# Two attention layers on one core: evenly alternating score passes and key maxima split on GpSimd in layer one, a running mean by a scan in layer two

### What does this kernel compute?

```python
# layer 0: attention with a relative bias
scores = einsum('bhtd,bhsd->bhts', q, k) / sqrt(8) + rpe_bias
out = (softmax(scores) @ v) @ w_out + b_out
# layer 1: causal attention, shaped by three gains per head
attn = softmax(where(causal, scores, neg))
uniform = tril(ones((s, s)) / row[:, None])          # mean of the values up to this row
new_attn = resid_gain * attn + skip_gain * eye - centre_gain * uniform
out = (new_attn @ v) @ cproj_w
# both: x = x + s * silu(gate branch)
```

### What was edited?

In layer one the order of passes becomes A0 B5 A1 B6 A2 B7 A3 B0 A4 B1 A5 B2 A6 B3 A7 B4, where B5 to B7 belong to the step two back and B0 to B4 to the step one back. The last values products, the division and the output projection of a finished entry move to later places of the step (9, 10 and 14). From step 3 on, GpSimd splits the maxima, in place of VectorE; the sign that the split gave them now comes from rows of minus one in `ks`. In layer two, the mean of the values up to a row was a matmul of centred values (a copy by ScalarE) with a triangular matrix; now one matmul gives the centred values transposed, VectorE scans them along the tokens, multiplies by 1/(t+1) and adds.

```diff
-    def __init__(self, count):
+    def __init__(self, count, even):
         self.count = count
-        self.order = [("A", 0), ("A", 1), ("A", 2)]
+        if even:
+            self.order = []
+            for j in range(count):
+                d = (j - 3) % count
+                self.order += [("A", j, 0), ("B", d, 2 if j < 3 else 1)]
+            return
+        self.order = [("A", 0, 0), ("A", 1, 0), ("A", 2, 0)]
         for j in range(count - 3):
-            self.order += [("B", j), ("A", j + 3)]
-        self.order += [("B", j) for j in range(count - 3, count)]
+            self.order += [("B", j, 1), ("A", j + 3, 0)]
+        self.order += [("B", j, 1) for j in range(count - 3, count)]
...
-    U = Units(8 if layer == 0 else 6)
+    U = Units(8 if layer == 0 else 6, layer == 0)
...
-    PROJECT = 10 if layer else 11
+    PROJECT = 10 if layer else 14
...
+        def parts_gpsimd(pool, s):
+
+            m = mx[:, s.buf()].rearrange("p t h -> p h t")
+            nothing = onespad[:].rearrange("p a b -> p (a b)")[:, 8:8 + 2 * H].rearrange("p (h t) -> p h t", t=2)
+            n = 4 * s.n()
+            pool.wait_ge(used["A"], NU * (s.n() + 1))
+            pool.wait_ge(mt_full, s.n(-1) + 1)
+            nc.gpsimd.tensor_tensor(m3[:, 0], m, nothing, ALU.add).then_inc(max_parts, 1)
+            pool.wait_ge(max_parts, n + 1)
+            nc.gpsimd.tensor_tensor(mres[:], m, m3[:, 0], ALU.subtract).then_inc(max_parts, 1)
+            pool.wait_ge(max_parts, n + 2)
+            nc.gpsimd.tensor_tensor(m3[:, 1], mres[:], nothing, ALU.add).then_inc(max_parts, 1)
+            pool.wait_ge(max_parts, n + 3)
+            nc.gpsimd.tensor_tensor(m3[:, 2], mres[:], m3[:, 1], ALU.subtract).then_inc(max_parts, 1)
...
+                if layer == 0 and s.has() and s.k >= LOOP:
+                    parts_gpsimd(pool, s)
...
+                n = 2 * s.n(-2)
+                nc.vector.tensor_tensor_scan(cum[:], v.onesT[:], misc[:, T:2 * T], 0.0, ALU.mult, ALU.add).then_inc(e_evac, 1)
                 nc.vector.tensor_tensor(on[:], misc[:, 0:T], on[:], ALU.add).then_inc(e_evac, 1)
+                dve.wait_ge(e_evac, n + 2)
+                nc.vector.tensor_tensor(cum[:], cum[:], v.share, ALU.mult).then_inc(shaped, 1)
+                dve.wait_ge(shaped, n + 1)
+                nc.vector.tensor_tensor(on[:], on[:], cum[:], ALU.add).then_inc(shaped, 1)
...
-                    if layer == 0 and pos == 1 and s.has(-2):
+                    if layer == 0 and pos == 10 and s.has(-2):
                         divide(s)
...
-                    if kind == "A" and j == NU - 1 and s.has():
+                    if kind == "A" and j == NU - 1 and s.has() and (layer or s.k < LOOP):
                         maximum_parts(s)
...
-                if layer:
-                    if s.has(-3):
-                        act.wait_ge(e_full, s.n(-3) + 1)
-                    nc.scalar.activation(vcen[:, b], pv[:, :, 1, :], ACT.Copy).then_inc(v_evac, 1)
...
-                    if layer == 0 and pos == 1:
+                    if layer == 0 and pos == 9:
                         last_values()
...
-                        n = P if layer == 0 else 2 * P
-                        w = v.wv0[:] if layer == 0 else v.wv1[:].rearrange("p a n -> p (a n)")
+                        w = v.wv0[:] if layer == 0 else v.wv1[:, 0, :]
                         for c in range(2):
-                            mm = nc.tensor.matmul(misc[:, n * c:n * c + n], xb[:, P * c:P * c + P], w,
+                            mm = nc.tensor.matmul(misc[:, P * c:P * c + P], xb[:, P * c:P * c + P], w,
...
-                        nc.tensor.matmul(misc[:, 0:T], v.wvs[:], batch_tokens(s, -2), start=True, stop=False,
-                                         skip_group_check=True)
-                        vc = vcen[:, s.buf(-2)]
-                        nc.tensor.matmul(misc[:, 0:T], vc[:, 0], cst[:, C_UT:C_UT + T], start=False, stop=False,
-                                         skip_group_check=True)
-                        nc.tensor.matmul(misc[:, P:T], vc[:, 1], cst[:, C_UT + T:C_UT + T + P], start=False, stop=True,
-                                         skip_group_check=True).then_inc(e_full, 1)
+                        nc.tensor.matmul(misc[:, 0:T], v.wvs[:], batch_tokens(s, -2), start=True, stop=True)
+                        nc.tensor.matmul(misc[:, T:2 * T], v.wv1[:, 1, :], batch_tokens(s, -2), start=True, stop=True
+                                         ).then_inc(e_full, 1)
...
-                    if kind == "B" and j >= 3 and j % 2 and s.has(-1):
-                        values(s, -1, j - 3)
-                        values(s, -1, j - 2)
+                    if kind == "B" and j >= 3 and j % 2 and U.exists(s.k, lag):
+                        values(s, -lag, j - 3)
+                        values(s, -lag, j - 2)
```

More of the change, by code:

```diff
@@ L68 @@
 W_LOADS, R_LOADS = 14, 5
-PAIR_OF_ONES = float.fromhex("0x1.007f00p+0")
+PAIR_OF_MINUS_ONES = float.fromhex("-0x1.017f00p+0")
 class Step:
@@ L142, in build @@
         v.bo = sb("bo", [P, D])
+        v.onesT = sb("onesT", [P, T])
         v.cols = sb("cols", [P, 8])
@@ L162, in build @@
         v.on = sb("on", [P, T])
+        v.share = v.cst[:, C_UT:C_UT + T]
+        v.cum = sb("cum", [P, T])
         v.yt = sb("yt", [P, T])
@@ L174, in build @@
         v.squares = v.probs[:, 6:8, :].rearrange("p a b -> p (a b)").rearrange("p (t d) -> p t d", d=D)
-        v.vcen = v.tabA[:, 0:6, 0:256].bitcast(F32).rearrange("p (b c) n -> p b c n", c=2)
         v.scratch = v.probs[:, 0:6, :].rearrange("p a b -> p (a b)")
@@ L393, in _ @@
                          zero.unsqueeze(1).broadcast_to([P, SLOT_TILES, D + 2])).then_inc(eb_load, 16)
-            sp.wait_ge(eb_load, 80)
+            sp.wait_ge(c_load, 16 * 3)
+            sp.dma_start(v.share, v.consts[0, C_UT:C_UT + T].partition_broadcast(P)).then_inc(eb_load, 16)
+            sp.wait_ge(eb_load, 96)
         @block.gpsimd
@@ L406, in _ @@
             pool.wait_ge(zeroed, 12)
-            nc.gpsimd.memset(v.ks[MROW:P].rearrange("p b h t -> p (b h t)").bitcast(F32), PAIR_OF_ONES).then_inc(zeroed, 1)
+            nc.gpsimd.memset(v.ks[MROW:P].rearrange("p b h t -> p (b h t)").bitcast(F32), PAIR_OF_MINUS_ONES).then_inc(zeroed, 1)
         @block.vector
@@ L414, in _ @@
             nc.vector.memset(v.onesb[:], 1.0).then_inc(copied, 1)
+            nc.vector.memset(v.onesT[:], 1.0).then_inc(copied, 1)
             nc.vector.memset(hid[RPE:RPE + 1, :], 1.0).then_inc(copied, 1)
@@ L499, in _ @@
             nc.tensor.transpose(ps[:, 3, 0:E], rw, eye[0:E, 0:E]).then_inc(router_mm, 1)
-            pe.wait_ge(copied, 3)
+            pe.wait_ge(copied, 4)
             pe.wait_ge(hidden, 6)
@@ L519, in _ @@
                     mm.then_inc(lg, 1)
-            pe.wait_ge(copied, 3 + 4 + 13)
+            pe.wait_ge(copied, 4 + 4 + 13)
             for k in range(6):
@@ L825, in _ @@
             pool.wait_ge(scaled, G)
-            nc.gpsimd.memset(v.ks[MROW:P, 1].bitcast(F32), PAIR_OF_ONES).then_inc(cleared, 1)
+            nc.gpsimd.memset(v.ks[MROW:P, 1].bitcast(F32), PAIR_OF_MINUS_ONES).then_inc(cleared, 1)
         @block.vector
@@ L946, with exists @@
 class Units:
-    def __init__(self, count):
+    def __init__(self, count, even):
         self.count = count
-        self.order = [("A", 0), ("A", 1), ("A", 2)]
+        if even:
[5 more added lines that the diff above has]
+        self.order = [("A", 0, 0), ("A", 1, 0), ("A", 2, 0)]
         for j in range(count - 3):
-            self.order += [("B", j), ("A", j + 3)]
-        self.order += [("B", j) for j in range(count - 3, count)]
-    def exists(self, k, kind):
-        return 0 <= (k if kind == "A" else k - 1) < B
+            self.order += [("B", j, 1), ("A", j + 3, 0)]
+        self.order += [("B", j, 1) for j in range(count - 3, count)]
+    def exists(self, k, lag):
+        return 0 <= k - lag < B
     def slot(self, k, pos):
@@ L967, in before @@
             kk, p = divmod(n, len(self.order))
-            kind, j = self.order[p]
-            if self.exists(kk, kind):
-                return kind, j, kk - k
+            kind, j, lag = self.order[p]
+            if self.exists(kk, lag):
+                return kind, j, kk - k - lag
             n -= 3
@@ L975, in attention @@
 def attention(nc, v, layer):
-    U = Units(8 if layer == 0 else 6)
+    U = Units(8 if layer == 0 else 6, layer == 0)
     NU = U.count
     ps, x, gate, xnT, probs, qs, ks = v.ps, v.x, v.gate, v.xnT, v.probs, v.qs, v.ks
-    cst, vpad, onespad, cols, xb, vcen = v.cst, v.vpad, v.onespad, v.cols, v.xb, v.vcen
+    cst, vpad, onespad, cols, xb, cum = v.cst, v.vpad, v.onespad, v.cols, v.xb, v.cum
     qkf, qkr, qk3, mx, mres, m3, mT = v.qkf, v.qkr, v.qk3, v.mx, v.mres, v.m3, v.mT
@@ L1014, in attention @@
     else:
-        e_full, e_evac = sem("e_full"), sem("e_evac")
+        e_full, e_evac, shaped = sem("e_full"), sem("e_evac"), sem("shaped")
         fin_done = sem("fin")
```

(82 more changed lines are left out.)

### Where does the old version spend its time?

How to read it: one execution, slowest core, us unless ns; L and a number is a source line. 1 busy time by engine, 2 the same in 40 slices (tenths; PEclk the granted TensorE clock), 3 DMA queues, 4 the chain that set the end, 5 groups by cost and what they waited for, 6 DMA issues and landing times. The chain is left out here.

```text
span 1077.1 us, 22724 instructions
## 1 busy us (share of the span) xinstructions
PE 875.7 (81%) x7845; PEld 555.3 (52%) x7846; DVE 717.9 (67%) x1180; ACT 462.5 (43%) x824; POOL 379.8 (35%) x369
## 2 busy tenths in 40 slices
PE   1884856998998899886999999326489999999996
PEld 0832433555555555543555555225266677777763
DVE  5554856999899999986665655265355666666662
ACT  1251423444444544443333333158255454545542
POOL 7007572000001100000677777472132425252523
PEclk9997987999999999998999999756699999999999
DMA  4897441332223333204122222240535353535320
GB/s 130 233 127 170 100 112 43 78 73 60 59 60 74 71 74 76 60 2 140 39 58 53 55 54 54 64 115 1 117 85 106 81 111 83 110 82 110 82 56 11
DMA packets 105383, 88.08 MB, mean 82 GB/s; under 512 B 12549, under 2 KB 97353, under 8 KB 102265
## 3 DMA queue, kind: packets, MB, share of 16 engines
q1 hardware_dynamic: 96636, 76.41, 31.7%
q0 software_dynamic: 4352, 8.99, 2.7%
q10 hardware_dynamic: 4352, 2.10, 0.9%
HBM read 45.56 MB, written 41.11 MB: 80 GB/s over the span
## 5 line engine op out<-in xcount | busy, mean ns | idle before, releaser
L1156 DVE TENSOR_REDUCE mx<-ps 128x4 f32<-128x1024 f32 (+1 forms) x224 | 270.2, 1219 | 127.2 <-PE ps L1370 89.7
L1300 ACT ACTIVATE probs<-probs 128x1024 f32<-128x1024 f32 x128 | 135.3, 1057 | 182.6 <-DVE probs L1166 180.1
L1166 DVE TENSOR_TENSOR probs<-ps,tabB 128x1024 f32<-128x1024 f32 x128 | 152.8, 1216 | 1.7 <-PE ps L1390 1.7
L1419 PE MATMUL ps<-probs,vpad 128*32 128x256 f32 (+1 forms) x2048 | 133.8, 362 | 14.9 <-ACT probs L1300 14.7
L1305 ACT ACTIVATE probs<-ps 128x1024 f32<-128x1024 f32 x96 | 96.5, 1024 | 101.1 <-PE ps L1428 43.8
L1123 POOL TENSOR_TENSOR probs<-probs 128x512 f32<-128x512 f32 x64 | 78.9, 1264 | 143.0 <-PE ps L1419 143.0
L1362 PE MATMUL ps<-tabA,eyeb 128*128 128x512 bf16 x256 | 99.6, 389 | 30.7 <-DVE probs L1166 18.0
L1110 POOL TENSOR_TENSOR qkr<-qkf,qk 128x512 f32<-128x512 f32 x28 | 32.3, 1154 | 254.2 <-ACT qk L1267 254.2
L1364 PE MATMUL ps<-ks,qs 96*128 96x256 bf16 x512 | 99.6, 276 | 0.0
L1390 PE MATMUL ps<-qs,ks 99*128 99x256 bf16 x512 | 75.3, 275 | 23.6 <-DVE mx L1156 17.9
L758 POOL TENSOR_TENSOR probs<-probs 128x256 f32<-128x256 f32 x72 | 53.4, 742 | 102.2 <-ACT probs L712 93.4
(11 more groups left out here) (222 smaller groups left out, 1600.1 us busy)
## 6 DMA issues: line engine op xcount, KB each, us to landing
parts_d<-qk SPq DMA_DIRECT2D x64, 192.0 KB, 2.3
qs<-parts_d SPq DMA_DIRECT2D x32, 384.0 KB, 4.9
ks<-parts_d SPq DMA_DIRECT2D x32, 384.0 KB, 6.7
parts_d<-qk SPq DMA_DIRECT2D x64, 128.0 KB, 1.9
slots_in<-probs SPq DMA_DIRECT2D x1, 4680.0 KB
probs<-slots_in SPq DMA_DIRECT2D x72, 65.0 KB, 1.8
parts_d<-qk SPq DMA_DIRECT2D x64, 64.0 KB, 1.6
probs<-mixed SPq DMA_DIRECT2D x16, 256.0 KB, 3.4
```

The lines of the kernel that those rows point to most:

```text
L1156: nc.vector.tensor_reduce(mx[:, s.buf(), t, heads[0]:heads[-1] + 1], ring[:, slot].rearrange("p (h n) -> p h n", n=w), AX.X, ALU.max).then ...
L1166: nc.vector.tensor_tensor(probs[:, j, :].rearrange("p (h n) -> p h n", n=T), ring[:, slot].rearrange("p (h n) -> p h n", n=T), v.tabB[:, h ...
L1300: nc.scalar.activation(probs[:, j, :], probs[:, j, :], ACT.Exp).then_inc(exp_done, 1)
L1419: mm = nc.tensor.matmul(od[32 * q:32 * q + 32, T * what + t0:T * what + T], lhs, probs[:, j, w * n:w * n + w], start=(j == 0 and what == 0 ...
```

### How fast was the old version?

| | before |
|---|---|
| time, median of 3 runs | 1073.96 us (1072.96 to 1074.55) |
| the profiled execution's own time | 1078.92 us |
| its span in the trace | 1077.1 us |
| TensorE busy | 875.7 us (81%) |
| VectorE busy | 717.9 us (67%) |
| ScalarE busy | 462.5 us (43%) |
| GpSimd busy | 379.8 us (35%) |
| 128x1024 maxima (L1156, both layers) | 224, mean 1219 ns |
| 128x1024 bias additions (L1166, layer one) | 128, mean 1216 ns |

### Did it help?

The kernel now needs 5.8% more time.

The changed kernel takes 1136.01 us (median of 8 runs, 1132.63 to 1140.19) against 1074.14 us of before (8 runs, 1072.96 to 1075.15): 1.0575 times as long, 95% interval 1.0556 to 1.0593. The profiled execution took 1134.92 us, its span is 1133.1 us.

A forecast was written before the change was run, and what follows sets the result against it. VectorE, with TensorE close behind, was taken to bound layer one, and TensorE layer two. Layer one's +17 us and layer two's -9 us summed to +8, so 1082 us, range 1060 to 1096 us.

The forecast's parts named there:

- following the engines through the three slots: Layer one: tracing VectorE and TensorE through a step gives about 24.8 us, +1.2 us on some 14 steps, about +17 us.
- TensorE's wait at the transpose: Layer one, step's end: the transpose waits for A7's maximum, then GpSimd's four operations plus handover, some 1.3 us.
- The three waits of VectorE that the prediction named: Layer one: VectorE idles about 1.3 us at step start, 1.6 us before A1, some 0.6 us more at A7.
- the 1.2 us of the sum: Layer one: predicted growth of each step, to about 24.8 us from 23.60 us, on some 14 steps.
- its handover: Layer one, before the transpose: GpSimd's four operations of about 0.24 us each plus passing on the result, some 1.3 us.
- took 9 us off: Layer two: TensorE's lighter values projection and shaping matmuls save 0.55 us on 16 steps, -9 us.
- the 0.6 us that the prediction took away: Layer two: halved values-projection columns and smaller shaping matmuls save TensorE about 0.6 us per step.
- The prediction's rival: Layer one: three slots hide the bursts, step about 22.3 us, total near 1047 us; chances faster 0.31, same 0.09.

### Why the kernel became slower, and why the prediction missed by so much

The prediction was 1082 us with a range of 1060 to 1096 us; 1136 us were measured. The direction and the place were right, the size was not.

**The main cause, as measured.** Of the 56.0 us between the two traces, 48.9 us arose between layer one's first and last transpose of the maxima. Another 8.4 us arose between the layers (307.4 instead of 299.0 us); with layer one put back that stretch took 298.4 us, so they came with layer one's change too. The even order leaves one pass (B4) between layer one's last maximum (A7) and the transpose that needs it, and the division now comes where the ring is full. So TensorE stands twice per step for 2.2 us, VectorE then waits on an empty ring, and at most of these waits (14 of 17 between 240 and 478 us) the granted clock of TensorE falls to half for about 3 us. The change without its new order and places (the split on GpSimd in the old order, and the scan) took 0.9859 of before; with them 1.0575. With the transpose, and the projections behind it, moved two places into the next step, the kernel took 1.0204; with useless products as well in the wait that was left, so that the clock stayed up, 1.0054. So the order with its places, the wait at the transpose and the clock were each shown by a run. No run moved the division alone, so what its place costs by itself is not shown.

**The step that failed: following the engines through the three slots.** The prediction did this at full clock and came to a step of 24.8 us, +1.2 us over before. It failed in two ways: it had no term for the clock, and it missed some waits.

The clock. The prediction took the durations of matmuls from a stretch in which the granted clock was 1.00. It named TensorE's wait at the transpose but not the one at the division, and did not ask what comes after a wait. Measured, the granted clock was 0.90 in the mean of layer one's steady part, and steps took 28.55, 27.48 and 29.30 us. With useless products in both of TensorE's waits, which hold the clock and leave the waits, the first two took 25.9 and 25.97 us: the clock accounts for 2.65 and 1.5 us of them. In the third step of that run TensorE stood at the loop's return instead, so that its share there is not known. What the Trainium skill tells ("TensorE: Matmul & The Clock Gate", "A second HAM failure mode: psum-queue depth-cycling") fits: frequent short pauses of TensorE between groups of matmuls let its clock swing, and throughput suffers though matmuls look normal at the full level. The trace agrees, with 14 falls to 0.50 between 240 and 478 us, each at a pause of 2.2 us.

The waits at full clock. The 25.9 us of that run are +2.3 us over the 23.6 us of before, about twice what was forecast. The three waits of VectorE that the prediction named were right in sum: at the first maximum of a step it expected 1.3 us, ahead of A1 1.6 us, ahead of A7 0.6 us, and at full clock they took 1.09, 1.62 and 0.69 us. GpSimd's four operations took 0.25 us each and 1.2 us together, as expected. What it missed are three smaller waits, ahead of B5 (0.69 us), A3 (0.55 us) and B1 (0.24 us), together 1.5 us.

In the mean the step grew by 4.8 us, four times the 1.2 us of the sum: 2.3 us by waits at full clock; the rest, about half, goes to the clock if the third step's share was like that of the others.

**GpSimd's part.** The prediction counted its handover among the costs. It is not the cause: with the split put back on VectorE in the new order the kernel took 1.0668 of before, slower than with GpSimd. In the old order GpSimd's split shortened a step from 23.6 to 22.7 us: VectorE has four operations less, and three of its additions hide GpSimd's.

**Layer two.** The prediction took 9 us off, mainly for TensorE's lost work. The scan alone, with layer one as before, gave 0.9968 (0.9948 to 0.9988), some 3.4 us. TensorE lost the work (the values projection lost half its columns), but in 180 us of layer two's middle its wait for the load of the stacked keys, ahead of a step's first pass, grew from 3.4 to 6.7 us, about 0.3 us per step. That is half of the 0.6 us that the prediction took away; it had allowed 0.05 us for it. The scan took 0.68 us, VectorE's further operations 0.4 us each, and in the changed kernel 2.0 us more passed between the last transpose and the end. No run isolated the load, so its part in the smaller gain is not shown.

**The strongest other side.** The prediction's rival, that three slots hide the bursts and a step falls to 22.3 us, did not come about in the new order: even with the late transpose and the clock held it took 24.0 us. The old order with the split on GpSimd took 22.7 us. Why 24.0 and not 22.7 us, with the clock up, stays open; the wait at the division is still there in that kernel.

### What carries over to other kernels?

An order of work that is even in the mean can still empty a ring: look at what lies between the last producer of a step and the instruction that the next step queues behind, and keep enough work there to cover the whole handover. Add to the price of every new wait of TensorE what its clock does afterwards; here a sum with durations from a trace at full clock came out too low once the engine paused. To tell a wait from the clock behind it, fill the wait with products that nobody reads and look whether the granted clock stays up: if steps then become shorter, it was the clock. Count them: here four such products per step gave 24.0 us in every step, while a kernel with 32 stood at its loop's return and lost there what it had won.

### What did the runs show of the hardware?

- In the changed kernel TensorE pauses twice per step for 2.2 us, with about 4.4 us of work between the pause at the division and the one ahead of the transpose. From 240 to 478 us the granted clock fell to half at all eight pauses ahead of the transpose and at six of nine at the division, each time for about 3 us. With the transpose moved into the next step, one pause of 2.2 us per step is left, and the clock still fell in eight of eleven steps; with that pause filled, in none.
- The kernel before has pauses too, the longest of its matmuls' waits in layer one's steady part 1.1 us. They did not let the clock fall once: 1.00 from 180 to 482 us.
- A step with one fall was 1.5 us longer than without (25.5 against 24.0 us with the late transpose, 27.48 against 25.97 us in the changed kernel), one with two falls 2.65 us (28.55 against 25.9 us).
- In the kernel with 16 useless products in each of the two pauses of a step, TensorE stood for 3.45 and 1.80 us at the return of the loop, with no engine named as releaser. The instruction queue of the DMA moved 3 packets (0.05 MB) in the 10 us around it, and none in the same kind of window of the changed kernel. The Trainium skill ("Runtime: NRT & Kernel Launch", "Instruction fetch mechanics") says that a taken branch to code that is no longer held must wait for a fetch. The trace fits that, but no run isolated it. The kernel with four such products per step had no such stall (24.10 us for the step at the return).
- A scan of 128x256 f32 from PSUM took 0.68 us on VectorE, where an addition of the same shape took 0.40 to 0.42 us.
